# Second and third small attention: the exponentials are computed from a second score product with keys on the partitions, in place of transposed probabilities

## The chip, the cores and the metric

One Trainium2 chip, one core of it. The metric is the device time of one execution in microseconds (us). The program has five engines: TensorE (PE; its weight loads are listed apart as PEld), VectorE (DVE), ScalarE (ACT), GpSimd (POOL) and SyncE (SP), which issues most of the transfers. All engines but the queues run their instructions in program order, and wait for each other through semaphores.

## What is computed

Four attention layers run over one stream `x` of 4 batch items with 256 tokens of width 256, against a context of 4 items with 512 tokens. The first (with 16 heads of width 128, twice, and an MLP) and the second (32 heads of width 8) are not touched by the change. The change concerns the last two, both with 16 heads of width 16:

```python
# layer "l2": keys and values from the normalised context, 512 keys
scores = jnp.einsum('bhtd,bhsd->bhts', Q, K) * scale
scores = jnp.where(mask, scores, jnp.float32(-jnp.inf))   # one mask row per item
attn = jax.nn.softmax(scores, axis=-1)
out = jnp.einsum('bhts,bhsd->bhtd', attn, V)
return hidden_states + jnp.tanh(gate) * (merge_heads(out) @ Wo.T)
# layer "l3": keys are the 512 context tokens and the 256 stream tokens, 768 keys
h = jnp.concatenate([x, latents], axis=1)
attn = jax.nn.softmax(where(full_mask, q @ kmat / DH, -inf))
attn_out = attn @ v @ out_w + out_b + residual     # then a norm and an MLP ("m3")
```

## The kernel before

`build` calls the stages one after the other; at the end of each stage all engines meet at a barrier. The order is: loading, `attention0` (first layer), `mlp` m0, `small_attention` with the constants L1 (second layer), a normalisation (n2), `small_attention` with L2, `small_attention` with L3, `mlp` m3.

`small_attention` (lines 817 to 1382) is called with L2 and L3 in the two stages that the change replaces. Numbers are kept to nearly fp32 accuracy by splitting each operand into a high and a low part (`fp32r`), so a projection is three products, `mm3` (lines 39 to 41). Projected queries and keys go to DRAM (`q_rows`, `k_rows`) and come back as stacks of 65 rows: high, low and high parts of one head's 16 features, and a last row that holds the mask (lines 953, 964, 968). One product of 65 rows gives the scores.

The work is cut into tiles of 128 queries of one head by all keys. An item has 32 tiles, a stage 128. For each tile, in a pipeline that is written out by hand:

- PE makes the scores (line 1083: one product of 512 columns in l2, two of 384 in l3) into a bank of PSUM;
- DVE copies them to `probs` and takes the row maximum in the same pass (line 1289);
- ACT makes the exponential in place (line 1187);
- PE transposes the tile, 128 columns at a time (line 1094: 4 in l2, 6 in l3);
- DVE copies half of the transposed tiles to SBUF (line 1300) and ACT the other half (line 1197);
- after four tiles PE multiplies by the values (line 1108). Four heads use the four groups of 32 columns of the array. The values have a column of ones, so the sum of the exponentials comes with the product. Then one transpose back (line 1111), a reciprocal and a multiplication on DVE (lines 1310, 1313).

The projections of item b+1 are put between the tiles of item b (`chunk_at`), the last products of an item between the first tiles of the next (`late_at`). Banks 0 to 3 hold scores, 4 and 5 transposed tiles, 6 projections, 7 values and output. GpSimd only clears buffers at the start. The order on PE for one tile, lines 1137 to 1150:

```python
for g in range(GT):
    if g + L.ahead < GT:
        scores(it, g + L.ahead)
    ...
    turn(it, g)
    ...
    if g in L.mix_at:
        mix(it, L.mix_at[g])
```

Of the kernel before, what the change touches and what calls it, by code (L numbers as in the profile page):

```python
# [5 lines left out]
FP32 = mybir.dt.float32  # L6
FP32R = mybir.dt.float32r
INT32 = mybir.dt.int32
UINT8 = mybir.dt.uint8
ALU = mybir.AluOpType  # L10
ACT = mybir.ActivationFunctionType
AX = mybir.AxisListType

P = 128
# [1369 lines left out]
                mix(B - 1, L.late_at[g])  # L1384


def token_stats(dve, tokens, tiles, stats, mv, stats_done, mv_ready):

    for t in tiles:
        dve.bn_stats(stats[:, t, :], tokens[:, t, :]).then_inc(stats_done, 1)  # L1390
    for i, t in enumerate(tiles):
        dve.wait_ge(stats_done, i + 1)
        dve.bn_aggr(mv[:, t, :], stats[:, t, :]).then_inc(mv_ready, 1)
# [336 lines left out]
    return cols  # L1730


def layouts(get):

    l0 = lambda n: get("L0_xattn_" + n)
    l1 = lambda n: get("L1_xattn_" + n)
    l2 = lambda n: get("L2_xattn_" + n)
    l3 = lambda n: get("L3_xattn_" + n)
    zero = np.zeros(D, np.float32)
    side = lambda *w: np.concatenate(w, 1)  # L1740
    row = lambda *v: np.concatenate(v)[None]
    ln, u, wq, lk, bq_lk = layer0_consts(l0)
    a = dict(x=get("x").reshape(T, D), ctx=get("ctx_2048").reshape(C, D),
             packs=layer0_packs(l0), ln=ln, u=u, wq=wq, lk=lk, bq_lk=bq_lk,
             fc1=l0("w_fc1"), fc2=l0("w_fc2"), fc2_bias=row(l0("b_fc2")),
             fc_cols=by_partition(l0("b_fc1"), l0("ln_mlp_scale"), l0("ln_mlp_offset")),
             l1_w=side(l1("Wq"), l1("Wk"), l1("Wv"), l1("Wo")), l1_cols=small_columns(l1("bq"), l1("bk")),
             l1_rows=row(l1("bv"), l1("bo")), l1_mask=get("mask_Bx1xSxS2_ff0").reshape(B, Q, S),
             l1_norm=row(l1("gamma"), l1("beta")),
             l2_w=side(l2("Wq").T, l2("Wk").T, l2("Wv").T, l2("Wo").T), l2_cols=small_columns(zero, zero),  # L1750
             l2_rows=row(zero, zero), l2_mask=get("mask_BxS2_bf1").view(np.uint8), l2_gate=l2("gate")[None],
             l2_norm=np.stack([by_partition(l2("ln_gamma")), by_partition(l2("ln_beta"))], 1),
             l3_w=side(l3("q_w"), l3("kv_w")[:, 0::2], l3("kv_w")[:, 1::2], l3("out_w")),
             l3_cols=small_columns(l3("q_b"), l3("kv_b")[0::2]), l3_rows=row(l3("kv_b")[1::2], l3("out_b")),
             l3_mask=get("mask_BxS2_ik0"),
             mlp1=l3("mlp_w1"), mlp2=l3("mlp_w2"), mlp2_bias=row(l3("mlp_b2")),
             mlp_cols=by_partition(l3("mlp_b1"), l3("postnorm_w"), zero))
    return {n: np.ascontiguousarray(v) for n, v in a.items()}


def build(nc, ins, out):
    with ExitStack() as ctx:
# [6 lines left out]
        with ExitStack() as of_layer2:  # L1769
            normed = [of_layer2.enter_context(nc.sbuf_tensor(f"normed_{n}", [P, KD, C], FP32R)) for n in ("hi", "lo")]  # L1770
            norm_stream_and_context(nc, sh, ins["l1_norm"], ins["ctx"], ins["l2_norm"], *normed)
            small_attention(nc, sh, L2, normed, ins["l2_w"], ins["l2_cols"], ins["l2_rows"], ins["l2_mask"],
                            ins["l2_gate"], sh.xs)
        attended = ctx.enter_context(nc.sbuf_tensor("attended", [P, XT, D], FP32))
        small_attention(nc, sh, L3, (sh.ctx_hi, sh.ctx_lo), ins["l3_w"], ins["l3_cols"], ins["l3_rows"], ins["l3_mask"],
                        None, attended)
        mlp(nc, sh, "m3", attended, ACT.Gelu_apprx_tanh, True, 1e-6, ins["mlp1"], ins["mlp2"], ins["mlp_cols"],
            ins["mlp2_bias"], out)
# [14 lines left out]
```

## Time and profile before

| what | us |
|---|---|
| median of three runs | 2225.72 |
| the three runs | 2219.53, 2226.03, 2225.72 |
| the profiled execution, first to last instruction (span); no other time is given for it | 2221.8 |
| first part, up to the end of n2 (not touched) | 1621.6 |
| stage l2 | 212.9 |
| stage l3 | 321.1 |
| m3 (not touched) | 66.2 |

The profile is one execution on the chip. A stage's time is the distance between the first transfers of one stage and the next. "Busy" is the time in which an engine worked, without the time of waiting and of semaphores; products on PE overlap, so their mean duration is longer than the distance between their starts. The granted clock is 1.00 at 2.4 GHz and 0.50 at 1.2 GHz.

### The profile page before, as it was taken

The page shows a single profiled execution, that of the slowest core. Times are in us where ns is not written, and L with a number is a line of the kernel's source. Part 1 is how long each engine was busy: PE and PEld are TensorE (multiplying, and loading weights), DVE is VectorE, ACT ScalarE, POOL GpSimd, SP SyncE. Part 2 cuts the span into 40 slices and gives each one's busy share as a digit, 9 for nine tenths or more (in the row PEclk, how much of TensorE's full clock was granted, in tenths as well). Part 3 has the DMA queues.
Part 4 walks back from the last instruction along what each step waited for, and adds up shares of the span by engine and source line. Part 5 has one row for each costly group of instructions (what it writes and reads, how often), then busy time and mean ns, then how long its engine had stood idle before and what let it go on. Part 6 is the DMA issues. An engine that isn't in the chain of part 4 may idle for free. (4 is left out here: it accounts for less than half of the span.)

```text
span 2221.8 us, 52851 instructions
## 1 busy us (share of the span) xinstructions
PE 1953.6 (88%) x16584; PEld 1682.1 (76%) x16584; DVE 1581.0 (71%) x4169; ACT 1289.0 (58%) x2688; POOL 548.1 (25%) x979
## 2 busy tenths in 40 slices
PE   4999999999689999999979699999449985888868
PEld 3888898988578989888867577777337774777757
DVE  5766766767566767766765598798748884787765
ACT  2655555655255555655543488688337773766652
POOL 2444444444134444444431000000120002000001
PEclk7999999999799999999989799999769997999999
DMA  5000000000000000000010311110145415434320
GB/s 190 24 18 19 19 14 19 19 5 20 17 6 21 15 19 19 9 16 19 20 41 1 107 32 55 56 33 17 43 124 125 125 34 148 86 94 88 72 56 19
DMA packets 60090, 103.87 MB, mean 47 GB/s; under 512 B 8770, under 2 KB 32776, under 8 KB 59156
## 3 DMA queue, kind: packets, MB, share of 16 engines
q1 hardware_dynamic: 58916, 101.04, 16.4%
q8 instruction: 95, 1.56, 0.3%
q14 instruction: 71, 0.58, 0.1%
q10 hardware_dynamic: 1008, 0.70, 0.1%
HBM read 66.82 MB, written 18.87 MB: 39 GB/s over the span
## 5 line engine op out<-in xcount | busy, mean ns | idle before, releaser
L356 POOL TENSOR_TENSOR probs<-probs,denom 128x512 f32<-128x512 f32 x256 | 266.4, 1040 | 503.9 <-DVE denom L694 501.6
L683 DVE CUSTOM_DVE_ANT_0 junk<-bank,zeros,lk_pair 128x512 f32<-128x512 f32 x256 | 189.8, 746 | 43.6 <-PE bank L41 40.6
L1187 ACT ACTIVATE l1probs<-l1probs,l1neg_max 128x512 f32<-128x512 f32 x256 | 183.7, 722 | 50.5 <-DVE l1neg_max L1289 48.8
L571 ACT ACTIVATE probs<-bank,neg_max 128x512 f32<-128x512 f32 x256 | 176.0, 687 | 61.1 <-DVE neg_max L683 61.0
L1289 DVE CUSTOM_DVE_ANT_0 l1probs<-bank,l1mask 128x512 f32<-128x512 f32 x256 | 175.0, 686 | 33.4 <-PE bank L1083 27.4
L700 DVE TENSOR_TENSOR pt_lo<-bank,pt_hi 128x512 fp32r<-128x512 f32 x256 | 172.4, 674 | 6.5 <-ACT pt_hi L584 6.5
L584 ACT ACTIVATE pt_hi<-bank 128x512 fp32r<-128x512 f32 x256 | 152.4, 595 | 35.9 <-PE bank L466 35.9
L1094 PE MATMUL bank<-ident,l1probs 128*128 128x128 f32 x1024 | 161.1, 280 | 9.2 <-ACT l1probs L1187 6.1
L1289 DVE CUSTOM_DVE_ANT_1 l3probs<-bank,l3zeros 128x768 f32<-128x768 f32 x128 | 122.2, 955 | 60.0 <-PE bank L1083 57.5
L39 PE MATMUL bank<-pt_hi,v_hi 128*128 128x256 f32 x512 | 153.9, 300 | 7.9 <-DVE xs L670 5.7
L1094 PEld LDWEIGHTS bank<-ident,l1probs 128*128 128x128 f32 x1024 | 122.1, 143 | 41.5 <-issue 15.7
L649 DVE SCALAR_TENSOR_TENSOR k_lo<-bank,cols,k_hi 128x512 fp32r<-128x512 f32 x128 | 96.1, 751 | 78.4 <-ACT k_hi L554 78.4
L466 PE MATMUL bank<-ident,probs 128*128 128x128 f32 x1024 | 150.7, 272 | 1.1 <-POOL probs L356 1.1
L39 PE MATMUL bank<-w_hi,ctx_hi 128*128 128x256 f32 x512 | 143.7, 281 | 1.5 <-DVE k_lo L649 1.5
L40 PE MATMUL bank<-pt_lo,v_hi 128*128 128x256 f32 x512 | 143.7, 281 | 0.0
L41 PE MATMUL bank<-pt_hi,v_lo 128*128 128x256 f32 x512 | 143.7, 281 | 0.0
L41 PE MATMUL bank<-w_hi,ctx_lo 128*128 128x256 f32 x512 | 143.3, 280 | 0.0
L40 PE MATMUL bank<-w_lo,ctx_hi 128*128 128x256 f32 x512 | 143.2, 280 | 0.0
L653 DVE TENSOR_TENSOR v_lo<-bank,v_hi 128x512 fp32r<-128x512 f32 x128 | 88.4, 692 | 75.3 <-ACT v_hi L557 75.3
L466 PEld LDWEIGHTS bank<-ident,probs 128*128 128x128 f32 x1024 | 123.0, 140 | 22.8 <-POOL probs L356 1.5
L1083 PE MATMUL bank<-l1k_stack,l1q_stack 65*128 65x512 f32 x256 | 126.7, 498 | 13.3 <-issue 13.3
L1094 PE MATMUL bank<-ident,l3probs 128*128 128x128 f32 x768 | 107.7, 277 | 33.9 <-DVE l3pt L1300 29.0
(378 smaller groups left out, 6045.3 us busy)
## 6 DMA issues: line engine op xcount, KB each, us to landing
raw<-in_packs_dram SPq DMA_DIRECT2D x17, 768.0 KB, 4.1
l3k_stack<-l_k_rows SPq DMA_DIRECT2D x48, 192.0 KB
l2k_stack<-l_k_rows SPq DMA_DIRECT2D x48, 128.0 KB
raw<-in_packs_dram SPq DMA_DIRECT2D x17, 277.0 KB, 2.7
wq_all<-in_wq_dram SPq DMA_DIRECT2D x2, 2048.0 KB, 8.0
l1q_stack<-l_q_rows SPq DMA_DIRECT2D x96, 32.0 KB
l2q_stack<-l_q_rows SPq DMA_DIRECT2D x48, 64.0 KB
l3q_stack<-l_q_rows SPq DMA_DIRECT2D x48, 64.0 KB
```

What stands on the lines that cost most here:

```text
L39: pe.matmul(out, lh, rh, start=start, stop=False)
L40: pe.matmul(out, lh, rl, start=False, stop=False)
L41: return pe.matmul(out, ll, rh, start=False, stop=stop)
L356: pool.tensor_tensor(probs[:, g % NPB, :], probs[:, g % NPB, :], denom[:, g % NPB:g % NPB + 1].broadcast_to([P, S]), ALU.mult)\
L466: last = pe.transpose(t_bank(g)[:, s * P:(s + 1) * P], probs[:, g % NPB, s * P:(s + 1) * P], sh.ident[:])
L571: act.activation(probs[:, g % NPB, :], s_bank(g), ACT.Exp, bias=neg_max[:, at], scale=SC0, accum_out=total[:, at]).then_inc(exp_ready, 1)
L584: act.activation(pt_hi[:, u % 2, :, g % 2 * P:(g % 2 + 1) * P], t_bank(g).rearrange("p (s q) -> p s q", s=ST), ACT.Copy).then_inc(pt_high, 1)
L683: dve.tensor_tensor_reduce(out=junk[:, g % 2, :], in0=s_bank(g), in1=zeros[:].broadcast_to([P, S]), scale=-SC0, scalar=lk_pair[:, b * QT + ...
L700: dve.tensor_tensor(pt_lo[:, u % 2, :, part], t_bank(g).rearrange("p (s q) -> p s q", s=ST), pt_hi[:, u % 2, :, part].bitcast(FP32), ALU.s ...
L1094: last = pe.transpose(sh.one(4 + m % 2)[:, s * P:(s + 1) * P], probs[:, g % L.NPB, (c * TP + s) * P:(c * TP + s + 1) * P], sh.ident[:])
L1187: act.activation(to, to, ACT.Exp, bias=at, scale=-1.0).then_inc(exp_ready, 1)
L1289: dve.tensor_tensor_reduce(out=probs[:, g % L.NPB, :].rearrange("p (c k) -> p c k", c=L.parts), in0=s_bank(g), in1=zeros[:].broadcast_to([ ...
```

## The change

`key_masked_attention` (with constants M2 and M3) takes the place of `small_attention` for l2 and l3; `small_attention` stays for l1.

- All projections of all four items are done first, ahead of the first scores, from `xs` and the context in SBUF directly, without copies of them; the eight banks of PSUM take turns. Each projected part is stored to DRAM three times, so that a stack can be loaded in fewer transfers.
- The unit of work is a group: four heads of one item, all 256 queries, all keys. There are 16 groups to a stage. A stack holds two pairs of heads: one at partitions 0 to 48, one at 64 to 112 (48 rows of parts and the mask row).
- For each group the scores are made twice. The first product (lines 1677, 1685) has the queries on the partitions; DVE only takes the row maxima of it (`tensor_reduce`, line 1892), two heads at a time in l2. The maxima are transposed by PE (line 1693), copied by ACT twice (lines 1825, 1829), split by GpSimd (line 1609) and written by four small transfers (line 1549) as two more rows, "shift", into the query stack, whose partner rows in the key stack are ones. The second product (line 1704, 51 rows) then has keys on the partitions and gives scores minus maximum.
- ACT makes the exponential straight from PSUM to SBUF (line 1802). It is already transposed, so the 128x128 transposes, the copies of transposed tiles and the copy to `probs` go.
- The product with the values (line 1713) has 256 columns in place of 128; its result is copied by DVE (line 1926), transposed back (line 1721), copied by ACT (line 1834), and normalised by GpSimd (line 1619). The output's split and last additions are GpSimd's too.
- In step G of the pipeline, PE makes the first scores of group G, the maxima's product of group G-1, the second scores of group G-2. A step has 8 slots in l2 and 12 in l3, one of them for each 512 columns of exponentials. Three banks are used in turn for second scores, maxima and back transposes, and all are freed by ACT.

```diff
+        order = [("x", 0), ("x", 1)]
+        for b in range(B):
+            order += [("q", b)] + [("k", b, kk, seg) for kk in range(KD) for seg in segs]
+            order += [("v", b, c) for c in range(self.KT // 2)] + ([("x", b + 2)] if b + 2 < B else [])
...
+        ring, ring_index = [], {}
+        for G in range(NG + 4):
+            for s in range(NS):
+                if 0 <= G - 2 < NG:
+                    ring.append(("st", G - 2, s))
+                if s == 2 and 0 <= G - 1 < NG:
+                    ring.append(("shift", G - 1))
+                if s == 5 and 0 <= G - 3 < NG:
+                    ring.append(("back", G - 3))
...
+        t_bank = lambda use: sh.one(4 + ring_index[use] % 3)
...
+            def load_stacks(G):
+                b, kk, h8 = G // 4, G // 2 % 2, G % 2 * 4
+                if G % 4 == 0:
+                    sp.wait_ge(q_stored, (b + 1) * 48)
+                if G % 2 == 0:
+                    sp.wait_ge(k_stored[kk], (b + 1) * 48 * len(L.segs))
+                if G >= 4:
+                    sp.wait_ge(st_done, (G - 3) * NS)
+                for half in range(2):
+                    at = h8 + 2 * half
+                    sp.dma_start(k_stack[G % 4][half * 64:half * 64 + ROWS_S, :, :].bitcast(FP32),
+                                 k_rows[b, kk].rearrange("(r h) k -> r h k", h=H8)[:, at:at + 2, :]).then_inc(stack_loaded[G % 4], 16)
+                    sp.dma_start(q_stack[G % 4][half * 64:half * 64 + 3 * HD, :, :].bitcast(FP32),
+                                 q_rows[b, kk].rearrange("(r h) q -> r h q", h=H8)[:, at:at + 2, :]).then_inc(stack_loaded[G % 4], 16)
+            def load_shift(G):
+                sp.wait_ge(shift_ready, G + 1)
+                for half in range(2):
+                    for n in range(2):
+                        row = half * 64 + ROWS_S + n
+                        sp.dma_start(q_stack[G % 4][row:row + 1, :, :].bitcast(FP32),
+                                     shift[n][half * 4:half * 4 + 4, :].bitcast(FP32)).then_inc(shift_loaded, 16)
...
+            for G in range(NG):
+                load_shift(G)
+                if G + 3 < NG:
+                    load_stacks(G + 3)
...
+                if 0 <= G - 1 < NG:
+                    pool.wait_ge(shift_copied, G)
+                    if G > 1:
+                        pool.wait_ge(shift_loaded, (G - 1) * 64)
+                    pool.tensor_tensor(shift[1], shift_full, shift[0].bitcast(FP32), ALU.subtract).then_inc(shift_ready, 1)
...
+            def scores(G, i):
+                pair, qt = i // 2, i % 2
+                n = G * 4 + i
+                if i == 0:
+                    pe.wait_ge(stack_loaded[G % 4], (G // 4 + 1) * 64)
+                if L.parts == 1:
+                    if n >= 2:
+                        pe.wait_ge(max_done, n - 1)
+                    for half in range(2):
+                        at = slice(half * 64, half * 64 + ROWS_S)
+                        pe.matmul(s_pair(n)[:, half, :], q_stack[G % 4][at, pair, qt * P:(qt + 1) * P],
+                                  k_stack[G % 4][at, pair, :], start=True, stop=True).then_inc(scores_done, 1)
+                else:
...
+            def shift_rows(G):
+                pe.wait_ge(max_done, (G + 1) * NSC)
+                bank_free(pe, ("shift", G))
+                pe.matmul(shift_bank(G), neg_max[:, G % 2, :], sh.ident[:], start=True, stop=True).then_inc(shift_turned, 1)
+            def scores_turned(G, s):
+                u, h = s // 4, head_order[s % 4]
+                base, pair = pair_of(h)
+                if s == 0:
+                    pe.wait_ge(shift_loaded, (G + 1) * 64)
+                bank_free(pe, ("st", G, s))
+                rows_of = slice(base, base + ROWS_T)
+                for k in range(2):
+                    at = slice((2 * u + k) * P, (2 * u + k + 1) * P)
+                    last = pe.matmul(t_bank(("st", G, s))[:, k * Q:(k + 1) * Q], k_stack[G % 4][rows_of, pair, at],
+                                     q_stack[G % 4][rows_of, pair, :], start=True, stop=True)
+                last.then_inc(st_done, 1)
+            def av(G, i):
+                pe.wait_ge(exp_done, G * NS + (i // 2 + 1) * 4)
+                if i == 0 and G > 0:
+                    pe.wait_ge(av_copied, G)
+                for h in range(4):
+                    last = pe.matmul(av_bank[h * 32:(h + 1) * 32, :], values[:, G // 4, i, G % 4 * 4 + h, :],
+                                     pt[unit(G, i // 2) % 2][:, h, i % 2, :], start=i == 0, stop=i == KT - 1)
...
+            pe.wait_ge(chunk_used, N_CHUNKS)
+            pe.wait_ge(values_blank, 2 * B)
+            pair_slots = {0: 0, 2: 1, 4: 2, 6: 3} if L.parts == 1 else {0: 0, 3: 1, 6: 2, 9: 3}
+            for G in range(NG + 4):
+                for s in range(NS):
+                    if 0 <= G - 2 < NG:
+                        scores_turned(G - 2, s)
+                    if G < NG and s in pair_slots:
+                        scores(G, pair_slots[s])
+                    for late in range(2):
+                        if s + late * NS in av_slots and 0 <= G - 2 - late < NG:
+                            for k in range(2):
+                                av(G - 2 - late, 2 * av_slots[s + late * NS] + k)
+                    if s == 2 and 0 <= G - 1 < NG:
+                        shift_rows(G - 1)
+                    if s == 5 and 0 <= G - 3 < NG:
...
+            def exp(G, s):
+                u, h = s // 4, head_order[s % 4]
+                act.wait_ge(st_done, G * NS + s + 1)
+                n = unit(G, u)
+                if n >= 2:
+                    act.wait_ge(av_done, (n - 1) * 2)
+                if n == 0:
+                    act.wait_ge(mask_ready, 2)
+                act.activation(pt[n % 2][:, h, :, :], t_bank(("st", G, s)).rearrange("p (s q) -> p s q", s=2), ACT.Exp)\
...
+            for G in range(NG + 4):
+                for s in range(NS):
+                    if s == 3 and 0 <= G - 1 < NG:
+                        act.wait_ge(shift_turned, G)
+                        if G > 1:
+                            act.wait_ge(shift_loaded, (G - 1) * 64)
+                        act.activation(shift[0], shift_bank(G - 1), ACT.Copy).then_inc(shift_high, 1)
+                        if G > 1:
+                            act.wait_ge(shift_ready, G - 1)
+                        act.wait_ge(shift_high, G)
+                        act.activation(shift_full, shift_bank(G - 1), ACT.Copy).then_inc(shift_copied, 1)
...
+            def maxima(G, i):
+                pair, qt = i // 2, i % 2
+                n = G * 4 + i
+                if G >= 2 and i == 0:
+                    dve.wait_ge(shift_turned, G - 1)
+                to = neg_max[:, G % 2, :].rearrange("p (h t) -> p h t", h=2)[:, :, pair * 2 + qt]
+                if L.parts == 1:
+                    dve.wait_ge(scores_done, 2 * n + 2)
+                    dve.tensor_reduce(to, s_pair(n), AX.X, ALU.max, negate=True).then_inc(max_done, 1)
+                else:
+                    for half in range(2):
+                        dve.wait_ge(scores_done, 2 * n + half + 1)
+                        dve.tensor_reduce(to[:, half:half + 1], sh.bank[half][:, :, 0:PW], AX.XY, ALU.max, negate=True)\
+                           .then_inc(max_done, 1)
...
+            for G in range(NG + 4):
+                for s in range(NS):
+                    if G < NG and s in pair_slots:
+                        maxima(G, pair_slots[s])
...
             norm_stream_and_context(nc, sh, ins["l1_norm"], ins["ctx"], ins["l2_norm"], *normed)
-            small_attention(nc, sh, L2, normed, ins["l2_w"], ins["l2_cols"], ins["l2_rows"], ins["l2_mask"],
+            key_masked_attention(nc, sh, M2, normed, ins["l2_w"], ins["l2_cols"], ins["l2_rows"], ins["l2_mask"],
                             ins["l2_gate"], sh.xs)
         attended = ctx.enter_context(nc.sbuf_tensor("attended", [P, XT, D], FP32))
-        small_attention(nc, sh, L3, (sh.ctx_hi, sh.ctx_lo), ins["l3_w"], ins["l3_cols"], ins["l3_rows"], ins["l3_mask"],
+        key_masked_attention(nc, sh, M3, (sh.ctx_hi, sh.ctx_lo), ins["l3_w"], ins["l3_cols"], ins["l3_rows"], ins["l3_mask"],
                         None, attended)
         mlp(nc, sh, "m3", attended, ACT.Gelu_apprx_tanh, True, 1e-6, ins["mlp1"], ins["mlp2"], ins["mlp_cols"],
```

The order on PE in stage l2 before, four tiles (`l2probs` are the exponentials, `l2pt` their transposed copies, `l2late` in the changed kernel the result of the product with the values):

```order
L1083 MATMUL bank<-l2k_stack,l2q_stack 128x512
L1094 MATMUL bank<-ident,l2probs 128x128 x4
L1111 MATMUL bank<-ident,l2av_sb 128x128
L1083 MATMUL bank<-l2k_stack,l2q_stack 128x512
L1094 MATMUL bank<-ident,l2probs 128x128 x4
L1083 MATMUL bank<-l2k_stack,l2q_stack 128x512
L1094 MATMUL bank<-ident,l2probs 128x128 x4
L1083 MATMUL bank<-l2k_stack,l2q_stack 128x512
L1094 MATMUL bank<-ident,l2probs 128x128 x4
L1108 MATMUL bank<-l2pt,l2values 32x128 x16
```

and now, one step (a group, which is eight such tiles), from its first second-score product to the last:

```order
L1704 MATMUL bank<-l2q_stack,l2k_stack 128x256 x2
L1677 MATMUL bank<-l2k_stack,l2q_stack 128x512 x2
L1704 MATMUL bank<-l2q_stack,l2k_stack 128x256 x4
L1677 MATMUL bank<-l2k_stack,l2q_stack 128x512 x2
L1713 MATMUL bank<-l2pt,l2values 32x256 x8
L1693 MATMUL bank<-ident,l2neg_max 8x128
L1704 MATMUL bank<-l2q_stack,l2k_stack 128x256 x4
L1677 MATMUL bank<-l2k_stack,l2q_stack 128x512 x2
L1704 MATMUL bank<-l2q_stack,l2k_stack 128x256 x2
L1721 MATMUL bank<-ident,l2late 128x128 x2
L1704 MATMUL bank<-l2q_stack,l2k_stack 128x256 x2
L1677 MATMUL bank<-l2k_stack,l2q_stack 128x512 x2
```

The transposes are gone; the product of the maxima (L1693) stands behind three pairs of second scores, two pairs of first scores and eight products with the values. The first row of the next step waits for the shift rows that it leads to.

The transfers on SP in stage l2 before, for one group of four heads:

```order
L953 DMA l2q_stack<-l_q_rows 16x4x256 x3
L964 DMA l2k_stack<-l_k_rows 16x4x512 x3
L968 DMA l2k_stack<-l2mask_row 1x4x512
```

and now, for one step (with buffer numbers; `l2x_t_hi` and `l2x_t_lo` hold the split maxima):

```order
L1549 DMA l2q_stack0<-l2x_t_hi 1x4x128
L1549 DMA l2q_stack0<-l2x_t_lo 1x4x128
L1549 DMA l2q_stack0<-l2x_t_hi 1x4x128
L1549 DMA l2q_stack0<-l2x_t_lo 1x4x128
L1539 DMA l2k_stack3<-l2_k_rows 49x1024
L1541 DMA l2q_stack3<-l2_q_rows 48x512
L1539 DMA l2k_stack3<-l2_k_rows 49x1024
L1541 DMA l2q_stack3<-l2_q_rows 48x512
```

Seven transfers became eight; four of them, the shift rows, now stand between a result of GpSimd and the next product of PE.

## Rows read from the trace of the kernel before

**Rows 1.** The page: span, and busy time by engine.

```profile
span 2221.8 us, 52851 instructions
PE 1953.6 (88%) x16584; PEld 1682.1 (76%) x16584; DVE 1581.0 (71%) x4169; ACT 1289.0 (58%) x2688; POOL 548.1 (25%) x979
```

**Rows 2.** Busy time in stretches: start:end and length, engines, clock, DMA share, GB/s.

```profile
1621.60:1834.50 212.90, 181.30 (x1968) 146.76 (x1968) 162.39 (x442) 142.32 (x254) 9.29 (x9) 0.93 0.42 107
1834.50:2155.60 321.10, 256.29 (x2960) 216.96 (x2960) 228.90 (x523) 197.84 (x324) 12.07 (x9) 0.95 0.38 87
```

**Rows 3.** Costliest groups, 1680 to 1740 us: busy, mean ns, idle before, releasers.

```profile
L1289 DVE CUSTOM_DVE_ANT_1 l2probs<-bank,l2zeros 128x512 f32<-128x512 f32 x46 | 31.5, 686 | 3.4 <-PE bank L1083 2.3 <-PE bank L1094 0.5
L1094 PE MATMUL bank<-ident,l2probs 128*128 128x128 f32 x180 | 27.6, 275 | 0.8 <-ACT l2probs L1187 0.6
```

**Rows 4.** The same view, 1920 to 2080 us.

```profile
L1289 DVE CUSTOM_DVE_ANT_1 l3probs<-bank,l3zeros 128x768 f32<-128x768 f32 x74 | 70.7, 955 | 26.9 <-PE bank L1083 24.6 <-PE bank L1094 0.6 <-issue 0.2
L1094 PE MATMUL bank<-ident,l3probs 128*128 128x128 f32 x440 | 61.4, 275 | 18.9 <-DVE l3pt L1300 15.6 <-ACT l3probs L1187 2.0
```

**Rows 5.** Timeline of PE, projections: start us, us, engine, line, operation.

```profile
1632.56 0.55 PE L39 MATMUL bank<-l2src_hi,l2w_hi 128*128 128x256 f32 x1 [2.77 <-DVE l2src_lo L1259]
...
1638.49 0.39 PE L41 MATMUL bank<-l2src_hi,l2w_lo 128*128 128x512 f32 x1
1638.72 0.39 PE L39 MATMUL bank<-l2src_hi,l2w_hi 128*128 128x512 f32 x1
...
1656.63 0.28 PE L41 MATMUL bank<-l2w_hi,l2src_lo 128*128 128x256 f32 x1
1656.75 0.28 PE L39 MATMUL bank<-l2w_hi,l2src_hi 128*128 128x256 f32 x1
...
1846.91 0.55 PE L39 MATMUL bank<-l3src_hi,l3w_hi 128*128 128x256 f32 x1 [3.44 <-DVE l3src_lo L1259]
```

**Rows 6.** Timeline of PE, scores and products with the values, l2 and l3.

```profile
1728.87 1.08 PE L1108 MATMUL bank<-l2pt,l2values 128*32 128x128 f32 x32
1729.88 0.50 PE L1083 MATMUL bank<-l2k_stack,l2q_stack 65*128 65x512 f32 x1
1730.21 0.60 PE L1094 MATMUL bank<-ident,l2probs 128*128 128x128 f32 x4
...
1959.81 1.52 PE L1108 MATMUL bank<-l3pt,l3values 128*32 128x128 f32 x48
1961.26 0.62 PE L1083 MATMUL bank<-l3k_stack,l3q_stack 65*128 65x384 f32 x2
1961.71 0.60 PE L1049 MATMUL bank<-ident,l3x_b 128*128 128x128 f32 x4
```

**Rows 7.** Groups by form, whole span: busy, mean ns, idle before.

```profile
L1632 ACT ACTIVATE m3a_full<-bank,m3cols 128x512 f32<-128x512 f32 x16 | 11.0, 688 | 23.4 <-PE bank L41 17.3 <-DVE m3a_lo L1675 6.1
L1205 ACT ACTIVATE l2av_sb<-bank 128x128 f32<-128x128 f32 x32 | 8.7, 270 | 6.2 <-PE bank L1108 6.0
L563 ACT ACTIVATE o_hi<-bank 128x256 fp32r<-128x256 f32 x128 | 49.4, 386 | 97.6 <-PE bank L41 97.6
L313 POOL TENSOR_TENSOR w_lo<-raw,w_hi 128x256 fp32r<-128x256 f32 x102 | 75.7, 742 | 8.2
L359 POOL TENSOR_TENSOR learned_p<-learned_e,denom 128x1 f32 x256 | 48.5, 189 | 0.0
```

**Rows 8.** Busy time in stretches of l3, columns as in rows 2.

```profile
1856.00:1864.00 8.00, 0.00 (x0) 0.00 (x0) 0.00 (x0) 0.00 (x0) 0.00 (x0) 0.54 0.75 188
1864.00:1872.00 8.00, 5.21 (x18) 4.27 (x19) 3.51 (x8) 2.87 (x4) 0.00 (x0) 0.50 0.96 205
1872.00:1880.00 8.00, 8.00 (x58) 7.40 (x57) 5.73 (x15) 3.08 (x6) 0.00 (x0) 0.89 0.01 2
1904.00:1907.00 3.00, 2.13 (x17) 1.64 (x17) 2.45 (x7) 2.08 (x4) 0.00 (x0) 1.00 1.03 131
```

**Rows 9.** DMA view of stage l2: GB/s in 40 equal slices of it.

```profile
GB/s 170 324 2 122 179 209 15 102 249 111 308 67 53 112 5 36 285 55 213 184 112 35 84 0 191 167 90 309 53 68 110 16 101 3 87 30 2 3 3 0
```

**Rows 10.** Transfers by tile (issue ns min/median/max), and issue to landing (last number, us).

```profile
L999 SPq DMA_DIRECT2D l2mask_row<-l2mask_bias x1: 752/752/752, 1632.8 to 1632.8; - x1
L277 SPq DMA_DIRECT2D lncol<-in_ln_dram x2: 339/342/346, 13.5 to 585.2; - x2
DMA to landing us min/median/max: 1.6/1.7/1.8
l2x_b<-xs SPq DMA_DIRECT2D x4, 256.0 KB, 2.4
```

**Rows 11.** Groups by form, stage l2, 1641 to 1834 us.

```profile
L1083 PEld LDWEIGHTS bank<-l2k_stack,l2q_stack 65*128 65x128 f32 x128 | 25.0, 196 | 17.0 <-issue 15.8 <-DVE l2neg_max L1289 1.0
```

More of the change, by code:

```diff
@@ L1384, in _, with __init__ @@
                 mix(B - 1, L.late_at[g])
+class Masked:
+    def __init__(self, name, keys, scale):
+        self.name, self.SK, self.scale = name, keys, scale
+        self.KT = keys // P
+        self.U = self.KT // 2
+        self.NS = 4 * self.U
+        self.SX = keys - S
+        self.W = 4 * D
+        self.PW = keys if keys <= 512 else keys // 2
+        self.parts = keys // self.PW
+        segs = [("ctx", 0, S)] + ([("x", S, self.SX)] if self.SX else [])
+        order = [("x", 0), ("x", 1)]
+        for b in range(B):
+            order += [("q", b)] + [("k", b, kk, seg) for kk in range(KD) for seg in segs]
+            order += [("v", b, c) for c in range(self.KT // 2)] + ([("x", b + 2)] if b + 2 < B else [])
+        self.chunks = order
+        self.n_chunk = {x: n for n, x in enumerate(order)}
+        self.segs = segs
@@ L1730, in small_columns, with head_minor @@
     return cols
+def head_minor(m):
+    return m.reshape(*m.shape[:-1], KD, H8, HD).swapaxes(-1, -2).reshape(m.shape)
 def layouts(get):
@@ L1749, in layouts @@
              l1_norm=row(l1("gamma"), l1("beta")),
-             l2_w=side(l2("Wq").T, l2("Wk").T, l2("Wv").T, l2("Wo").T), l2_cols=small_columns(zero, zero),
+             l2_w=side(head_minor(l2("Wq").T), head_minor(l2("Wk").T), l2("Wv").T, l2("Wo").T), l2_cols=small_columns(zero, zero),
              l2_rows=row(zero, zero), l2_mask=get("mask_BxS2_bf1").view(np.uint8), l2_gate=l2("gate")[None],
              l2_norm=np.stack([by_partition(l2("ln_gamma")), by_partition(l2("ln_beta"))], 1),
-             l3_w=side(l3("q_w"), l3("kv_w")[:, 0::2], l3("kv_w")[:, 1::2], l3("out_w")),
-             l3_cols=small_columns(l3("q_b"), l3("kv_b")[0::2]), l3_rows=row(l3("kv_b")[1::2], l3("out_b")),
+             l3_w=side(head_minor(l3("q_w")), head_minor(l3("kv_w")[:, 0::2]), l3("kv_w")[:, 1::2], l3("out_w")),
+             l3_cols=small_columns(head_minor(l3("q_b")), head_minor(l3("kv_b")[0::2])), l3_rows=row(l3("kv_b")[1::2], l3("out_b")),
              l3_mask=get("mask_BxS2_ik0"),
```

358 lines of the change are left out of this document (added).

## The prediction

> **What bounds the kernel now.** I read the page first: PE is busy 88% of 2221.8 us [rows 1], an average over stages. The busy time in stretches puts l2 at 212.9 us and l3 at 321.1 [rows 2]; only these two can change. Inside them the costliest groups tell the limit. In l2, 46 tiles pass in 60 us, 1.30 us each, and DVE waits little: its copy with maximum (L1289) takes 686 ns and is never idle long [rows 3]. In l3, 74 tiles pass in 160 us, 2.16 each; the same line takes 955 ns, but DVE now waits 24.6 us for score banks and PE 15.6 us for DVE's copies of transposed tiles [rows 4]: the two hold each other up. The transposes that the change removes are 27.6 of 60 us and 61.4 of 160 us of PE's records [rows 3, 4]. So both stages have something to win; the question is what the new chain costs.
>
> **Prices.** The sum is made against the profiled execution, 2221.8 us; the runs' mean (2223.8) is 2.0 above, their median 3.9. A projection product takes 0.12 us for 256 columns, 0.23 for 512, start to start [rows 5]. One score product of 512 columns takes 0.33 to the next instruction, two of 384 take 0.45, so 0.225 each [rows 6]: about 0.05 over the columns' own time. The second scores have 256 columns: 0.12 + 0.05 = 0.165. Products with the values take 1.01 us a round of four heads and 128 queries in l2, 1.45 in l3 [rows 6] (16 and 24 instructions, two records each); the new round has as many instructions of twice the columns, so 2.0 us a group in l2 and 2.9 in l3. An ACT pass of 512 from PSUM takes 688 ns, 256 take 386, 128 take 270 [rows 7]. A DVE reduction isn't in the trace; the bounds are the 955 ns that L1289 takes for 768 and, by its slope from 686 for 512 (1.05 ns an element), 1.22 us for 1024.
>
> **Stage l2, new.** *Projections, 46 us.* 11.0 us pass to the first product (1632.56 against 1621.60) [rows 2, 5]; I keep it, the weights and their split being the same. An item then costs PE 12 x 0.12 (queries) + 12 x 0.23 (keys) + 24 x 0.12 (values) + 0.4 = 7.4, four items 30. Cold start adds about 4: after idle the granted clock is 0.50 for 8 us and 0.89 in the next [rows 8]. 1 for the tail. ACT and DVE work beside it, about 3 and 6 us an item by [rows 3, 7]; the nine stores of 256 KB an item are 2.25 MB, 7.0 us at the 324 GB/s that a slice of l2 reaches [rows 9], just hidden. At the 205 GB/s of [rows 8] they would take 11, and both stages together 33 us more: that goes into the upper end.
>
> *First two steps, 11.4.* Four reductions at 1.22 and the first product, 5.2, then the shift chain, 6.2.
>
> *The loop, 15 x 8.7 = 130.5.* The maxima's product of a group follows, on PE, the second scores of the group before, and these wait for their own shift rows. So each step contains once: three second-score slots (0.33 each), two pairs of first scores (0.42), eight products with the values (1.0) and the maxima's product with its drain (0.4), 3.2 together; two ACT copies of 8x128 at about 0.27 and the hand-overs, 4.0; GpSimd's subtraction, between 0.189 (one column) and 0.742 (256) [rows 7], taken 0.45: 4.5. Then SP issues four transfers. From SBUF to SBUF an issue takes 0.75, of a small load 0.34 [rows 10]; I take 0.68, near the like one, so the last starts 2.0 later. It lands after 1.7 (a small load) to 2.4 (256 KB) [rows 10]; 2.0 gives 8.6, and 0.1 to wake PE 8.7. With all low values the loop is 7.3, with all high 9.2. What else a step holds is under it: PE 7.4 in all, ACT 8 x 0.688 + 0.27 x 2 + 0.39 = 6.4, DVE 4 x 1.22 + 0.5 = 5.4. GpSimd's normalising costs nothing while this cover stands.
>
> *End, 20.8.* The last group's step without first scores 6.9, then 13.9: last values 1.0, two PE turns, two ACT and one DVE pass 2.6, GpSimd's normalising, split and additions eight times 0.742 [rows 7], output product 2.8 at half clock, hand-overs. Nothing covers this tail.
>
> Sum 208.7, with 0.4 for the barrier 209.1: **l2 gains 3.8.**
>
> **Stage l3, new.** Projections 58: 11.9 to the first product [rows 5], four items of 10.2 (keys and values each 4.1), 5 as above. First steps 14: eight reductions of 0.955 and the chain 6.2. The loop alone is 8.9, so PE decides: first scores 16 x 0.225 = 3.6 in turn, or 1.8 if the two row halves (partitions 0 and 64) run together, as the four column groups of the values visibly do [rows 6]; 24 second scores 4.0; values 2.9; maxima and back turn 0.6; output turn and product 0.5. That is 9.8 to 11.6; I take the first scores together, the second in turn, since their banks come free one at a time, and 0.4 for the changes between shapes: 10.2. ACT has 12 x 0.688 + 0.93 = 9.2 (8.1 at 0.60 a pass), DVE 8 x 0.955 + 0.6 = 8.2: hidden, narrowly. 14 steps at 10.2 = 142.8; the last two have no first scores, ACT's 9.2 decides, 18.4; end 14. Sum 247.2, with the barrier 247.6: **l3 gains 73.5.**
>
> Transfers moved: eight SP issues a step in place of seven, about 5 us of 8.7. A step loads 0.6 MB of stacks in l2 (0.8 in l3), 4.6 us (6.1) at the 131 GB/s seen with all DMA engines busy [rows 8]; they are issued right behind the shift rows, so they drain 4 to 5 us into the next step, as the next shift rows start at 4.5. The margin is under 1 us.
>
> Span 2221.8 - 3.8 - 73.5 = 2144.5; with 2.0 around it **2146.5**.
>
> **The rivals.**
> *A, all overlaps.* Both score products run their halves together, ACT keeps 0.60 a pass: l3 steps of 8.9, bound by the loop: 14 x 1.3 + 2 x 0.3 = 19 less, **2127**; with short issues (0.34) the l2 loop is 7.4, 20 less again, 2107. For it speak the column groups of [rows 6]; against it, that no row here shows two row halves at once. The Trainium skill, "TensorEngine Tiling (Array Packing)", Key Properties, says that tiles on different rows execute in parallel; by it both products would halve and this rival holds.
> *B, nothing overlaps and weight loads show.* Every score product has its own weights, of 128 columns. Serial first scores add 1.8 a step, and 16 loads uncovered by half of their 196 ns [rows 11] 1.6 more: 14 x 3.4 = 48 in l3 and 0.3 x 15 = 4 in l2, **2198**. Against it: today's projections change weights for every product and start every 0.12 us [rows 5]. The Trainium skill, "TensorE: Matmul & The Clock Gate", Part 3, The mechanism, has a weight load overlap a running product only where the row groups differ; [rows 5] have the same rows and contradict it. With serial halves alone it would be 2146.5 + 25 = 2172.
> *C, slower: the shift rows queue behind the stacks.* Both stages step at the loop T: 165 + 31 T against 534.0 now, so T = 11.9 decides. If the stacks move at half that rate, they still hold the queue for 4 us when the shift rows come, T = 12.5, and the time is 2223.8 + 18.5 = **2242**. For it: stage loads at DMA share 1.03 [rows 8], and that nothing can run ahead of the loop. Against: 16 engines would have to be slower than in that row.
> *D, no change.* T near 11.9, about 2224.
>
> **How the numbers follow.** Forecast (2127 to 2172 around it) 0.52, A 0.17, B 0.16, D 0.05, C 0.10. The range 2105 to 2205 holds A's low end and B, and leaves out C, D and little more. About 0.3%, 6.7 us, can be told from no change. Faster 0.85, same 0.05, slower 0.10.
>
> **What would show it.** In the trace of the changed kernel: l2 near 209 and l3 near 248 us; the first projection still 11 to 12 us into each stage. In l2 the first second-score product (L1704) of a step waits for the transfers of L1549, with steps of 8.7 us, L1549's issues near 0.68. In l3 that wait is short, steps are 10.2, PE is busy over 90%, and pairs of L1677 and L1685 start closer than 0.225 apart. L1892 takes 1.2 us in l2 and 0.95 in l3. I am wrong if L1704 waits for L1549 in l3 too for more than 2 us a step (C), if ACT is the engine that never waits there (A), if the projections take over 50 us in l2 (stores), or if a reduction from PSUM is much slower than L1289, since at 1.3 us each DVE would bound l3.

## The result, and the profile after

The changed kernel takes 2212.5 us (median of five, 2209.5 to 2220.0) against 2225.7 before: a ratio of 0.995, with a 95% interval of 0.993 to 0.997. The forecast was 2146.5, its range ended at 2205. The sign is right, the size is a sixth of what was forecast. The page of the profiled execution, beside [rows 1]:

```profile
span 2210.7 us, 46961 instructions
PE 1927.9 (87%) x14728; PEld 1591.3 (72%) x14728; DVE 1451.4 (66%) x3561; ACT 1186.3 (54%) x2600; POOL 629.2 (28%) x1131
```

Busy time in stretches, columns as in [rows 2]; the first is stage l2, the second l3, each from its first transfer to that of the next stage:

```profile
1624.07:1855.56 231.49, 178.96 (x1232) 115.47 (x1232) 107.80 (x138) 100.99 (x210) 47.83 (x85) 0.73 0.28 90
1855.56:2144.92 289.36, 233.15 (x1840) 158.92 (x1840) 153.23 (x219) 135.56 (x280) 53.78 (x85) 0.81 0.30 94
```

Against [rows 2], l2 is 18.6 us longer and l3 31.7 shorter; forecast were 3.8 and 73.5 shorter. The column that moved is the granted clock: 0.93 and 0.95 before, 0.73 and 0.81 now. The same view of the two loops, from the second group's shift rows to the last group's:

```profile
1690.16:1827.66 137.50, 118.86 (x883) 70.39 (x883) 71.42 (x81) 74.89 (x161) 26.94 (x55) 0.76 0.19 54
1941.56:2116.66 175.10, 151.94 (x1328) 95.31 (x1327) 104.90 (x137) 103.64 (x216) 27.00 (x55) 0.82 0.19 57
```

PE's records cover 86% and 87% of the loops, and yet its granted clock is 0.76 and 0.82 in the mean. From one copy of the maxima (L1829) to the next, a step takes 9.66 us in l2 and 12.3 in l3 (mean of 15; forecast 8.7 and 10.2). They are uneven: 7.5 to 11.3 in l2, 9.4 to 16.5 in l3. One step of l2 in the timeline of DVE, then of PE:

```profile
1709.66 1.23 DVE L1892 TENSOR_REDUCE l2neg_max<-bank 128x2 f32<-128x1024 f32 x1 [2.08 <-PE bank L1677]
1710.80 0.41 DVE L1926 COPY l2late<-bank 128x256 f32<-128x256 f32 x1
```

```profile
1709.43 0.39 PE L1704 MATMUL bank<-l2q_stack,l2k_stack 51*128 51x256 f32 x2
1711.27 0.44 PE L1721 MATMUL bank<-ident,l2late 128*128 128x128 f32 x2 [1.45 <-DVE l2late L1926]
...
1712.30 1.57 PE L1713 MATMUL bank<-l2pt,l2values 128*32 128x256 f32 x16
1713.79 0.80 PE L1704 MATMUL bank<-l2q_stack,l2k_stack 51*128 51x256 f32 x4
...
1716.43 1.93 PE L1713 MATMUL bank<-l2pt,l2values 128*32 128x256 f32 x16
```

The brackets tell it. PE issues the first scores of slot 4 and, right behind slot 5, wants to turn the last group's output back (L1721). That needs a copy on DVE (L1926), whose data have been there since the last round of values (done at about 1708), but the copy stands in DVE's queue behind the reduction of those very scores, 1.23 us. So PE stands idle for 1.45 us. The last row is a round of 16 products with the values at the lower clock, 1.93 us. At the full clock it takes 1.07, in l3:

```profile
2006.49 1.07 PE L1713 MATMUL bank<-l3pt,l3values 128*32 128x256 f32 x16
```

The granted clock through that step, in stretches of busy time:

```profile
1702.40:1709.40 7.00, 7.00 (x52) 3.95 (x45) 3.60 (x4) 2.84 (x8) 0.65 (x3) 0.51 0.27 86
1709.40:1711.40 2.00, 0.55 (x5) 0.35 (x4) 1.56 (x2) 1.49 (x3) 0.34 (x1) 1.00 0.00 1
1711.40:1712.40 1.00, 1.00 (x10) 0.59 (x14) 0.00 (x0) 0.61 (x2) 0.00 (x0) 1.00 0.02 4
1712.40:1719.40 7.00, 7.00 (x52) 3.94 (x51) 3.79 (x4) 2.96 (x7) 0.54 (x2) 0.52 0.30 82
```

PE works for seven microseconds at 1.2 GHz, gets 2.4 GHz as it comes to the gap, has it for the gap and a microsecond more, and loses it. The next step repeats this. The wait is in nearly every step of both loops, while the wait that the prediction had at the centre, for the shift rows, comes twice, both in l2 (the waits: engine, line, releaser; us in total, times, longest):

```profile
PE bank L1721 <- DVE l3late L1926: 21.2, 14, 1.7
...
PE bank L1721 <- DVE l2late L1926: 16.7, 14, 1.5
...
PE bank L1704 <- DMA l2q_stack<-l2x_t_lo: 4.4, 2, 3.1
```

### The profile page after: what moved, and what is told of

Its sections match the earlier page's. It is cut to its first block and busy times, and to the rows that moved or that the text cites. A ratio compares the mean times of both kernels' runs of the same rounds, so it can differ in the third digit from the quotient of the medians.

```text
span 2210.7 us, 46961 instructions
## 1 busy us (share of the span) xinstructions
PE 1927.9 (87%) x14728; PEld 1591.3 (72%) x14728; DVE 1451.4 (66%) x3561; ACT 1186.3 (54%) x2600; POOL 629.2 (28%) x1131
## 5 line engine op out<-in xcount | busy, mean ns | idle before, releaser
L1896 DVE TENSOR_REDUCE l3neg_max<-bank 128x1 f32<-128x768 f32 x128 | 116.3, 950 | 70.8 <-PE bank L1685 70.8
L554 ACT ACTIVATE k_hi<-bank,cols 128x512 fp32r<-128x512 f32 x128 | 88.0, 687 | 82.0 <-PE bank L41 82.0
```

## The experiments

Two theories stood against each other. *Clock*: the gap ahead of L1721 is what brings the clock down, and PE at the lower clock sets the steps. *Slack*: the gap is only where PE waits for something that would bind anyway (the shift rows, the maxima).

**1. The copy ahead of the reduction (`e1_copy_early`).** One statement of DVE moves up.

```diff
 for s in range(NS):
+    if s == 3 and 0 <= G - 3 < NG:
+        ...
+        dve.tensor_copy(av_sb, av_bank).then_inc(av_copied, 1)
     if G < NG and s in pair_slots:
         maxima(G, pair_slots[s])
-    if s == 4 and 0 <= G - 3 < NG:
-        ...
-        dve.tensor_copy(av_sb, av_bank).then_inc(av_copied, 1)
```

> The DVE copy of the product with the values (L1926) is put ahead of the row maxima of slot 3 or 4 instead of behind them; nothing else changes. Theory (clock): the gap of 1.1 to 1.6 us that PE has in every step ahead of the back transposes (L1721) is what lets the granted clock fall to 0.50 for a part of every step. Then the gap shrinks under 0.4 us, the granted clock in the l2 loop rises from about 0.75 to over 0.9, steps go from 9.7 to 8 us or less in l2 and from 12.2 to about 10.3 in l3, and the time is 2150 to 2180 us. Rival (the gap is slack): the chain of the shift rows or the row maxima sets the step, the wait only moves to another place, the clock stays under 0.85, and the time stays within 10 us of 2212.

Measured: 2153.3 us, ratio to before 0.966 (0.963 to 0.969). The loops, and PE in one step of l2:

```profile
1693.60:1800.80 107.20, 95.58 (x882) 56.28 (x881) 70.28 (x81) 71.55 (x161) 26.75 (x56) 0.96 0.24 70
1913.60:2059.40 145.80, 141.94 (x1328) 88.30 (x1327) 106.09 (x137) 99.99 (x216) 26.90 (x55) 0.93 0.23 68
```

```profile
1716.78 0.50 PE L1704 MATMUL bank<-l2q_stack,l2k_stack 51*128 51x256 f32 x2
1717.35 0.41 PE L1721 MATMUL bank<-ident,l2late 128*128 128x128 f32 x2
...
1718.41 1.07 PE L1713 MATMUL bank<-l2pt,l2values 128*32 128x256 f32 x16
1719.41 0.50 PE L1704 MATMUL bank<-l2q_stack,l2k_stack 51*128 51x256 f32 x2
1720.79 0.38 PE L1704 MATMUL bank<-l2q_stack,l2k_stack 51*128 51x256 f32 x1 [0.89 <-DMA l2q_stack<-l2x_t_lo]
```

The gap is gone, the clock is 0.96 and 0.93, steps take 7.65 and 10.35 us, and stages 202.4 and 258.1. The waits at L1721 were 16.7 + 21.2 = 37.9 us; the two stages win 29.1 + 31.3 = 60.4, so more came back than the gap itself. Only now does the first second-score product wait for the shift rows in the plain steps of l2, 0.89 us: the forecast bound shows once PE is fast enough.

**2. Twelve useless products in the gap (`e3_filler`).** To tell the clock from the gap's length, the gap was filled in place of removed.

```diff
-pe.wait_ge(av_copied, G + 1)
 bank_free(pe, ("back", G))
+for _ in range(12):
+    pe.matmul(t_bank(("back", G))[:, 2 * P:4 * P], w_hi[:, 0, 0:P], src_hi[:, 0, 0:Q], start=True, stop=True)
+pe.wait_ge(av_copied, G + 1)
```

> Twelve products of 256 columns, of no use, are added to every step, in the bank of the back transposes and ahead of the wait for the copy, where PE stood idle 1.1 to 1.6 us; they take 1.4 us at the full clock, 2.6 us at half. Results are the same. Theory (clock): PE that does not stand idle keeps the full clock; the granted clock in the loops rises over 0.9 and the time falls in spite of the added work, to 2150 to 2195 us. Rival: the clock has another cause; steps grow by 0.3 to 1.5 us each, time 2215 to 2260 us.

Measured: 2176.4 us, 0.978 (0.975 to 0.981). The loops:

```profile
1692.00:1806.00 114.00, 109.17 (x1013) 72.69 (x1010) 68.61 (x79) 71.06 (x154) 25.86 (x54) 0.98 0.23 65
1921.00:2073.00 152.00, 149.00 (x1466) 100.28 (x1458) 101.04 (x133) 100.61 (x211) 26.58 (x54) 0.96 0.22 65
```

PE does more, DVE's copy stands where it stood, and the kernel is 36 us faster. What rose with it is the granted clock, 0.98 and 0.96 for 0.76 and 0.82. Here the gap is filled, in experiment 1 it is taken out; an estimate from the two times is 36 us for the clock (2212.5 to 2176.4) and 23 for the gap (2176.4 to 2153.3).

**3. The same products where the clock is already up (`e6_copy_filler`).** Experiments 1 and 2 together, as the counter-test.

> The early copy and the twelve added products in every step together. Theory (clock): with the early copy the clock is up already (0.96 and 0.93 in the loops), so the products only cost their time, 0.7 to 1.4 us a step in 32 steps: 2175 to 2200 us, slower than the early copy alone (2153). Rival (the added products help for another reason, by spreading PE's work): 2140 to 2155 us.

Measured: 2175.9 us, 22.6 more than experiment 1. So the products cost what work costs; what they gained in experiment 2 was the clock. With them it doesn't matter where the copy stands (2176.4 and 2175.9).

**4. The same products over 49 rows (`e9_filler_49`).** Both operands of experiment 2's products are cut to partitions 0 to 48 (`w_hi[0:49, ...]`, `src_hi[0:49, ...]`), the height of the first scores.

> The changed kernel with the same twelve added products a step, ahead of the wait for the copy, but over 49 rows of the array in place of 128. The run with 128 rows took 2176 us with a granted clock of 0.97 and 0.95 in the loops. If the clock follows PE's busy time alone, this one is the same: 2170 to 2182 us, clock over 0.9. If products over few rows do not hold it, the clock stays near 0.8 and the added products cost time: over 2205 us.

Measured: 2196.9 us, 0.987 (0.986 to 0.989): between the two forecasts. The loops:

```profile
1690.00:1818.00 128.00, 124.57 (x1036) 81.14 (x1034) 71.00 (x82) 73.14 (x157) 25.88 (x55) 0.87 0.20 59
1937.00:2095.00 158.00, 154.74 (x1483) 103.50 (x1486) 105.19 (x137) 103.31 (x217) 27.00 (x55) 0.94 0.22 65
```

PE's records cover 97% of l2's loop, as against 96% in experiment 2, and the clock is 0.87 where it was 0.98 there. Stage l2 takes 231.2 us, no less than the 231.5 of the changed kernel (experiment 2: 211.9); nearly half of the 19 us lies behind the loop, where the clock is 0.50 from 1822 us to the end of the stage. Stage l3 takes 274.9 us (272.0).

**5. The old l2, the new l3 (`e2_l3_only`).** The call in `build` and the two weight layouts go back for l2.

> Stage l2 is done by the old small_attention, l3 by the new one. If the stages are independent, l2 takes its old 213 us in place of 231, and the time is 2192 to 2196 us: the change lost about 18 us in l2 and won about 32 in l3. If the new l2 leaves something for l3 or the old one costs something (loads, clock), it lies outside 2188 to 2200.

Measured: 2188.9 us, 0.983 (0.979 to 0.986), 3 us under the expected 2192 to 2196 but within the bounds for independent stages. l2 takes 213.7 and l3 283.2 us in its profile. The change as it stood lost in l2 and won in l3. That l3 is 6.2 us shorter here than in the changed kernel (289.4) is not explained; the four executions of this run lie 14 us apart (2181.4 to 2195.9).

**6. The high rows first (`e5_hi_first_only`, and with the early copy `e4_copy_hi_first`).** Two of the four shift transfers go out before GpSimd subtracts.

```diff
-sp.wait_ge(shift_ready, G + 1)
-for half in range(2):
-    for n in range(2):
+for n in range(2):
+    sp.wait_ge((shift_high, shift_ready)[n], G + 1)
+    for half in range(2):
```

> The changed kernel with only the order of the shift transfers altered: the rows of high parts are issued before GpSimd's subtraction, so the chain of the shift rows is 0.7 to 0.9 us shorter; the late copy (L1926) stays behind the reduction. If PE at the low clock sets the changed kernel's steps, the shorter chain changes little: 2200 to 2215 us. If the chain of the shift rows sets them, 31 steps gain 0.7 us each: 2185 to 2192 us.

> As the run with the early copy, and the two shift rows of high parts are issued as soon as ScalarE has them, before GpSimd's subtraction, so that two issues of 0.57 us lie beside the second copy and the subtraction: the chain of the shift rows is 0.7 to 0.9 us shorter. If that chain sets the step once the gap is gone, the time is 15 to 28 us below the run with the early copy; if PE sets it, within 5 us of it.

Measured: alone 2207.4 us, 0.989 (0.983 to 0.995), which cannot be told from the changed kernel; its steps are 9.56 and 12.29 us, where they were 9.66 and 12.3. One of its four executions took 2186.1, inside the rival's range, the others 2206.9 to 2211.9; only one of the latter was profiled, so what the fast one did differently is not known. With the early copy 2138.0, 0.961 (0.958 to 0.964), 15.4 less than experiment 1; l2 191.1 us and l3 254.5. The same edit is worth little while the late copy's gap and its low clock are there, and 15 us without them. In the profiled execution of the changed kernel the chain of shift rows did not bind; behind the clock it was the next thing that did, in l2 (plain steps go from 7.1 to 6.4 us).

**7. Two heads of the same half in turn (`e8_head_order`).** `head_order = (0, 1, 2, 3)` on the last kernel.

> On the run with early copy and high rows first (2138 us): the second scores take the heads in the order 0, 1, 2, 3, so that two following slots lie on the same half of the rows in place of alternating. If products on different row halves run together, this costs up to 1 us a step in l3, 15 us and more: over 2148 us. If they run one after the other, as two products of 256 and two of 512 columns in 0.66 us suggest, it stays within 5 us of 2138.

Measured: 2139.5 us against 2138.0, no difference. This settles nothing on the halves: with either order about as many second scores start within 0.03 us of the one before (104 and 103 of 640, by their starts in the two traces), so the edit did not change how often they run together. That they do is shown under "Row halves" below.

**8. Two stores for three (`e7_two_stores`).** On the 2138 us kernel; high and low parts are stored once, and a stack's repeated part is read twice from DRAM. The stores of the keys (those of the queries are cut alike, and a stack is loaded in eight transfers, not shown):

```diff
-for r in range(3):
+for r in range(2):
     sp.dma_start(k_rows[b, kk, r * P:(r + 1) * P, at:at + n],
-                 k_part[r % 2][:, kk, at:at + n].bitcast(FP32)).then_inc(k_stored[kk], 16)
+                 k_part[1 - r][:, kk, at:at + n].bitcast(FP32)).then_inc(k_stored[kk], 16)
```

> On the run with early copy and high rows first (2138 us): each part of queries and keys is stored to DRAM twice in all (high, low) in place of three times, and a stack is loaded in eight transfers in place of four. If the stores bound the projections (DMA share 0.9 to 1.0 there), l2's projections lose 3 to 6 us and l3's 6 to 9: 2124 to 2131 us. If PE, ScalarE or VectorE bound them, or the four more issues on SP delay the shift rows, it stays within 4 us of 2138 or is slower.

Measured: 2142.0 us, executions from 2126 to 2144: no gain. l3 shrank to 246.4, but l2 grew to 206.6. Its steps from the third to the sixth are 10.1 to 11.2 us long, and the trace shows why:

```profile
1694.00:1735.00 41.00, 41.00 (x244) 23.16 (x244) 21.66 (x24) 20.54 (x44) 5.68 (x14) 0.50 0.20 61
1740.00:1806.00 66.00, 60.56 (x542) 35.82 (x542) 42.50 (x51) 43.88 (x98) 19.71 (x39) 0.92 0.23 66
```

For 41 us PE's records leave no idle time (their ends are modelled), and it still has only 1.2 GHz. With the clock up the same loop runs at 0.92 with PE idle for 8%. So a gap isn't needed for the low clock, and the theory in its simple form (the gap lowers it) is not the whole of it.

**9. Warming up at the entry of the loop (`e10_two_stores_warm`, `e11_warm`).** Sixteen products of 256 columns and 128 rows once per stage, ahead of the first wait for shift rows, on experiments 8 and 6.

> On the run with two stores (2142 us, with one execution of 2126; in its profile l2's loop stood at the clock 0.50 for 40 us with no idle time of PE): 16 products of use to nobody, over 128 rows, once per stage, in the wait for the first shift rows. If the clock at the entry of the loop decides in which way the loop runs on, l2's steps are 6.4 to 8 us from the first on and the time is 2115 to 2127 us. If not, l2's first steps stay at 10.1 us and the time at 2138 to 2146.

> The same 16 products once per stage on the run with the early copy and the high rows first (2138 us), which ran at the full clock from the third step on: a gain of the low steps at the entry of each stage, 2 to 5 us each, 2128 to 2136 us; if the entry clock does not matter there, 2138 to 2142.

Measured: 2142.4 (2134 to 2154) and 2139.4 us: neither gains, both lie in the range named for an entry clock that does not decide. In l2 the entry is faster (second step 6.2 us for 9.4), and l2 takes 188.3 us for 191.1 in the second kernel; but there l3 loses 7.3 (261.8 against 254.5). 2.2 of them lie ahead of its first scores, and its first step is 12.0 us for 9.4: without the products PE did not wait for shift rows in l3, so there was no gap for them. In the first kernel l2 takes 197.5 us for 206.6, but its third step is 8.9 us again, at a clock of 0.79 from 1692 to 1700 us, and its sixth 11.2. A warm entry does not hold the clock.

**10. Two stores in l3 alone (`e12_two_stores_l3`).**

> Early copy and high rows first in both stages, two stores of each part in l3 alone. In the run with two stores in both stages l3 took 246.4 us against 254.5, and l2, at the low clock for 40 us, 206.6 against 191.1. If the stores bound l3's projections and nothing else differs, 8 us below 2138: 2128 to 2133 us. If the gain in l3 came from the later start or another clock, 2136 to 2142.

Measured: 2131.2 us (2130.5 to 2133.8), ratio 0.958 (0.956 to 0.959): the best version, 94 us below the kernel before and 81 below the change as it was. l2 takes 191.1 and l3 249.0 us. From the start of l3 to its first scores 54.5 us pass (1814.38 to 1868.91), against 62.8 with three stores in experiment 6: the stores had bound the projections there.

## Why the prediction was wrong

*The step that failed* is "The loop" and its twin in l3, in one sentence: "What else a step holds is under it: PE 7.4 in all ... DVE 4 x 1.22 + 0.5 = 5.4". DVE's sum was right and PE's too high (6.3 us of records in a plain step of experiment 6, at the full clock), and both were wrong as cover. DVE's copy was counted by its length, not by its place: behind a reduction that PE had only just made possible, with PE's next product waiting for it. And every price of PE was taken at the full clock, with 4 us of cold start once per stage, while [rows 2] showed 0.93 to 0.95 for the old loops and nothing for the new. The profile could not have shown the new clock; that the prediction had no rival with the loop at the lower clock was its gap. What the runs showed instead: in the three equal steps of l2 PE's records take 8.8 us and its wait for the copy 1.4, together the step of 10.2, and the chain behind the shift rows lies under that. The span of the forecast was 66.2 us short; l2 had 22.4 of it and l3 41.8; 4.6 and 7.1 of these are the projections'. Moving one copy returns 60.4.

Point by point:

- **First product**: forecast after 11.0 and 11.9 us; 12.0 (1636.09) and 10.2 (1865.77). Near.
- **Projections**: forecast 46 and 58 us to the first scores; 50.6 and 65.1. Over 50 in l2 was named as a sign of being wrong. The upper end that was named, the stores, came true in part: with two stores l2 reaches its first scores 46.8 us after its start (experiment 8), l3 after 54.5 (experiment 10).
- **Prices of instructions**: the reductions 1.22 and 0.95 us as forecast; subtraction 0.45 as forecast; an issue 0.57 for 0.68; an exponential 0.59 for 0.688. In this the steps were right or a little dear.
- **The loop of l2**: priced at 8.7, low end 7.3. In experiment 1 the wait for the shift rows ends steps of 7.1, below the low end: the chain from the maxima's product on takes 5.1 us (1715.69 to 1720.79; forecast 5.9, with the 0.4 of that product), PE's part ahead of it 2.0 and not 2.8. Mechanism right, size too large by a fifth.
- **The loop of l3, "PE decides"**: right at the full clock, with a price 0.7 too high for 10.2. Plain steps of the changed kernel there are 10.4 to 10.5, with the gap of 1.6 in them, and 9.5 in experiment 1, of which PE's records cover 9.3. That the changed kernel's plain steps come near 10.2 is luck: the gap makes up for the price.
- **Row halves**: forecast together for the first scores, in turn for the second, and 0.05 us extra for each product. The extra shows nowhere, and both kinds run together where the two halves' products stand next to each other. In the changed kernel (first rows below) four second scores take 0.35 us up to the first scores (0.48 in turn by [rows 5]), and two first scores lie within 0.40 us, where one alone takes 0.39 (1762.58). In experiment 1 (last rows) six second and four first scores take 1.13 us up to the next round of values; in turn it would be 6 x 0.12 + 4 x 0.23 = 1.64, together half of that. In the round at 1762.24 two second and two first scores take 0.66, near the 0.70 in turn; why this round gains so little is open. In the changed kernel 112 of l2's 384 score products and 127 of l3's 640 start within 0.03 us of the one before. So the forecast had the first scores right and the second, like the extra, too dear.

```profile
1759.45 0.51 PE L1704 MATMUL bank<-l2q_stack,l2k_stack 51*128 51x256 f32 x4
1759.80 0.40 PE L1677 MATMUL bank<-l2k_stack,l2q_stack 49*128 49x512 f32 x2
...
1762.24 0.38 PE L1704 MATMUL bank<-l2q_stack,l2k_stack 51*128 51x256 f32 x1
1762.25 0.49 PE L1677 MATMUL bank<-l2k_stack,l2q_stack 49*128 49x512 f32 x1
1762.46 0.28 PE L1704 MATMUL bank<-l2q_stack,l2k_stack 51*128 51x256 f32 x1
1762.58 0.39 PE L1677 MATMUL bank<-l2k_stack,l2q_stack 49*128 49x512 f32 x1
1762.90 1.07 PE L1713 MATMUL bank<-l2pt,l2values 128*32 128x256 f32 x16
```

```profile
1720.79 0.38 PE L1704 MATMUL bank<-l2q_stack,l2k_stack 51*128 51x256 f32 x1 [0.89 <-DMA l2q_stack<-l2x_t_lo]
1720.90 0.50 PE L1677 MATMUL bank<-l2k_stack,l2q_stack 49*128 49x512 f32 x1
1721.02 0.28 PE L1704 MATMUL bank<-l2q_stack,l2k_stack 51*128 51x256 f32 x1
1721.13 0.39 PE L1677 MATMUL bank<-l2k_stack,l2q_stack 49*128 49x512 f32 x1
1721.24 0.52 PE L1704 MATMUL bank<-l2q_stack,l2k_stack 51*128 51x256 f32 x4
1721.48 0.50 PE L1677 MATMUL bank<-l2k_stack,l2q_stack 49*128 49x512 f32 x2
1721.92 1.07 PE L1713 MATMUL bank<-l2pt,l2values 128*32 128x256 f32 x16
```

- **Rival A** (all overlaps): its conditions came true in part, as the halves do run together and an exponential takes 0.59 us. Its l3 steps of 8.9 did not come: they are 9.5 at the full clock. For the changed kernel it failed where the forecast did, at the clock and the copy. The Trainium skill, "TensorEngine Tiling (Array Packing)", Key Properties, lets different tiles of the array run in parallel. The rows above agree for the two row halves: 1.13 us for what takes 1.64 in turn.
- **Rival B** (weight loads show): no. The last rows above hold ten products with weights of their own in 1.13 us, and in turn their columns alone would take 1.64.
- **Rival C** (shift rows late, slower): no. L1704 waited for them twice in the changed kernel, and the high rows first, alone, gained nothing that can be told.
- **Rival D** (about no change) came nearest in time, by another mechanism than its own.

With the copy moved, the time comes to 2153 against 2146.5 forecast, partly by luck: l2 is 6.7 us under its sum (202.4 against 209.1) and l3 10.5 over (258.1 against 247.6). In l2 longer projections (50.9 us for 46) stand against shorter steps (7.65 for 8.7); in l3 half of the excess is the projections' (63.2 for 58).

## What to carry to other kernels

Cost a moved instruction by what stands ahead of it on its queue when its data are ready, not by its length. When a change removes PE's work from a stage, work out each PE-bound step at both levels of the clock, and look at the granted clock before any wait: here the same edit of the shift transfers was worth nothing that could be told at the low clock and 15 us at the high one. A cheap test is to add work and to read the granted clock beside the time: here useless products made the kernel 36 us faster, and l2's loop went from 0.76 to 0.98.

## What the runs showed that was not expected

- A loop can settle at the lower clock. In the changed kernel three steps of l2 in a row take 10.2 us, with the clock at about 0.5 for seven of them; in experiment 8 it stands at 0.50 for 41 us with no idle time between PE's records. What ends that state is open: there the clock rose at 1736 us, after the first output turn (four transposes of 128 rows at 1729) and ahead of the first output product (1736.6), and nothing was tried that isolates this.
- Products on different row halves can start in another order than the program has: the first score at 1762.25 starts ahead of the second score at 1762.46, which stands before it. So what was said at the start, that all engines run their instructions in program order, does not hold for PE's two row halves against each other.
- The Trainium skill, "TensorE: Matmul & The Clock Gate", Part 1, HAM oscillation, puts a falling clock down to idle gaps of PE. Experiment 1 goes the same way (without the gap 0.96 for 0.76), though the page's example is a wait for transfers and the gaps here are 1.1 to 1.7 us long; the 41 us at 0.50 without an idle record don't fit. Experiments 2 and 4 differ only in the rows that the added products cover, 128 and 49, and l2's loop was granted 0.98 and 0.87; what lies behind that is open too.
